# A graph attention layer whose score sums move to TensorE, with one exponential per score

### What does this kernel compute?

```python
h = (x @ W + b).reshape(Bb, Nn, H, D)
a_i, a_j = (a[:D, 0], a[D:, 0])
e_i = jnp.einsum('bnhd,d->bnh', h, a_i)
e_j = jnp.einsum('bnhd,d->bnh', h, a_j)
e = e_i[:, :, None, :] + e_j[:, None, :, :]
e = jnp.where(e > 0, e, 0.2 * e)
e = jnp.where(adj[..., None] > 0, e, NEG)
attn = jax.nn.softmax(e, axis=2)
out = jnp.einsum('bijh,bjhd->bihd', attn, h)
...
x = _layernorm(x + _L0_gnn_ref(x, adj, L0_gnn_W, L0_gnn_b, L0_gnn_a), axis=-1)
x = _layernorm(x + _L1_gnn_ref(x, adj, L1_gnn_W1, ...), axis=-1)
```

### What does the change do?

TensorE projects x with a 128-column matrix in which columns 32h and 32h+1 hold head h's two score vectors. VectorE makes two sides of the result: in `left`, row 32h is e_i and row 32h+1 is ones; in `right`, row 32h is ones and row 32h+1 is e_j (the other 30 rows are zero). A product of the two over the head's 32 rows is e_i + e_j, so the scores stand in PSUM as a whole. Heads 0 and 1 are bent by a ScalarE Prelu and then masked by VectorE; heads 2 and 3 are masked and then bent by VectorE. One exponential per score follows, and the maximum of two exponentials is gone. The scores take four banks of PSUM, and the two tiles share one buffer for transposed weights. The values have three buffers where they had two, and the order of the work on every engine is new.

```diff
-        ejp = ps[0].rearrange("p (h n) -> p h n", h=H)
+        ep = [ps[h // 2 * 3][:, h % 2 * BANK:(h % 2 + 1) * BANK].rearrange("p (t n) -> p t n", t=NT) for h in range(H)]
...
-            def exps(b, q, t, first=False):
-                if t == 0:
+            def bend_scores(b):
+                act.wait_ge(e_ready, b + 1)
+                if b >= 2:
+                    act.wait_ge(pt_ready, 2 * b - 2)
+                dst = em[b % 2].rearrange("p (t h n) -> p t h n", t=NT, h=H)[:, :, 0:2, :]
+                nc.scalar.activation(dst, ps[0].rearrange("p (h t n) -> p t h n", h=2, t=NT), ACT.Prelu,
+                                     alpha=0.2).then_inc(bent_act, 1)
+            def exponentials_of(b, t):
+                if t == 1:
                     act.wait_ge(bias_ready, b + 1)
-                    if not first:
-                        act.wait_ge(pt_ready, 2 * b - 2)
+                    act.wait_ge(bent_dve, b + 1)
                 for h in range(H):
-                    c = slice(t * 1024 + h * N, t * 1024 + (h + 1) * N)
-                    nc.scalar.activation(ex[q][:, c], em[q][:, c], ACT.Exp, bias=l0s[q][:, 4, t, h:h + 1])
-                    last = nc.scalar.activation(em[q][:, c], em[q][:, c], ACT.Exp, scale=0.2,
-                                                bias=l0s[q][:, 5, t, h:h + 1])
+                    c = em[b % 2][:, t * 1024 + h * N:t * 1024 + (h + 1) * N]
+                    last = nc.scalar.activation(c, c, ACT.Exp, bias=negmax[b % 2][:, t, h:h + 1])
                 last.then_inc(exp_done, 1)
-            def copy_weights(b, t, first=False):
+            def copy_weights(b, t):
                 act.wait_ge(pt_ready, 2 * b + t + 1)
-                if not first:
+                if b:
                     act.wait_ge(out_ready, b)
                 nc.scalar.activation(pt[:, :, :, t * P:(t + 1) * P],
-                                     ptp[t][:, :].rearrange("p (j h n) -> p j h n", j=NT, h=H),
+                                     ptp[:, :].rearrange("p (j h n) -> p j h n", j=NT, h=H),
                                      ACT.Copy).then_inc(pt_copied, 1)
-            def copy_sums(b, first=False):
+            def copy_sums(b):
                 act.wait_ge(out_ready, b + 1)
-                if not first:
+                if b:
                     act.wait_ge(rowt_ready, b)
                 nc.scalar.activation(sums, ps[1][:, 512:1024], ACT.Copy).then_inc(sums_copied, 1)
-            def attend(b, q, start=False, end=False):
-                first = start and b == 0
-                exps(b, q, 0, start and b < 2)
-                if not first:
-                    copy_weights(b - 1, 1, start and b == 1)
-                exps(b, q, 1)
-                copy_weights(b, 0, first)
-                if not first:
-                    copy_sums(b - 1, start and b == 1)
-                if not end:
-                    transposed_x(b + 2, q)
-            transposed_x(0, 0)
-            transposed_x(1, 1)
-            attend(0, 0, start=True)
-            attend(1, 1, start=True)
-            for b in range(2, B - 3, 2):
-                attend(b, 0)
-                attend(b + 1, 1)
-            attend(B - 2, 0, end=True)
-            attend(B - 1, 1, end=True)
-            copy_weights(B - 1, 1)
-            copy_sums(B - 1)
+            for b in range(-2, B + 1):
+                if 0 <= b < B:
+                    exponentials_of(b, 1)
+                if 0 <= b - 1 < B:
+                    copy_weights(b - 1, 1)
+                if 0 <= b < B:
+                    exponentials_of(b, 0)
+                if 0 <= b + 1 < B:
+                    bend_scores(b + 1)
+                if 0 <= b - 1 < B:
+                    copy_sums(b - 1)
+                if 0 <= b + 2 < B:
+                    transposed_x(b + 2, b % 2)
+                if 0 <= b < B:
+                    copy_weights(b, 0)
...
-                    last = nc.tensor.matmul(hp[:, t, :], xit[q][:, t * P:(t + 1) * P], w0v[:, :], start=True, stop=True)
-                last.then_inc(hp_ready, 1)
-                if not first:
-                    pe.wait_ge(em_ready, 2 * b)
-                for h in range(H):
-                    last = nc.tensor.matmul(ejp[:, h, :], vjb[:, h, :], xit[q], start=True, stop=True)
-                last.then_inc(ej_ready, 1)
-            def transpose_weights(b, q, t, first=False):
-                pe.wait_ge(pmax_done, 2 * b + t + 1)
-                if not first:
-                    pe.wait_ge(pt_copied, 2 * b + t - 1)
+                    nc.tensor.matmul(hp[:, t, :], xit[b % 2][:, t * P:(t + 1) * P], w0raw, start=True, stop=True)
+                nc.tensor.matmul(vxp, wide_v, xit[b % 2], start=True, stop=True).then_inc(projected, 1)
+            def outer_sums(b):
+                pe.wait_ge(sides_ready, b + 1)
+                if b:
+                    pe.wait_ge(em_ready, 2 * b - 1)
+                    pe.wait_ge(bent_act, b)
+                for t in range(NT):
+                    for h in range(H):
+                        own = slice(32 * h, 32 * h + 32)
+                        last = nc.tensor.matmul(ep[h][:, t, :], left[own, t * P:(t + 1) * P], right[own, :], start=True, stop=True)
+                last.then_inc(e_ready, 1)
+            def transpose_weights(b, t):
+                pe.wait_ge(exp_done, 2 * b + 2 - t)
+                if 2 * b + t:
+                    pe.wait_ge(pt_copied, 2 * b + t)
                 for jt in range(NT):
                     for h in range(H):
                         c = t * 1024 + h * N + jt * P
-                        last = nc.tensor.transpose(ptp[t][:, jt * 512 + h * P:jt * 512 + (h + 1) * P],
-                                                   ex[q][:, c:c + P], ident[:, :])
+                        last = nc.tensor.transpose(ptp[:, jt * 512 + h * P:jt * 512 + (h + 1) * P],
+                                                   em[b % 2][:, c:c + P], ident[:, :])
                 last.then_inc(pt_ready, 1)
...
+            for b in range(-2, B + 1):
+                if 0 <= b - 1 < B:
+                    transpose_weights(b - 1, 1)
+                if 0 <= b + 1 < B:
+                    outer_sums(b + 1)
+                if 0 <= b + 2 < B:
+                    turn_x(b + 2)
+                if 0 <= b - 1 < B:
+                    weighted_sums(b - 1)
+                if 0 <= b < B:
+                    transpose_weights(b, 0)
+                if 0 <= b - 1 < B:
                     sums_to_rows(b - 1)
-                if not end:
-                    project_x(b + 2, q)
-            pe.wait_ge(pick_ready, 1)
-            turn_x(0, 0, True)
-            project_x(0, 0, True)
-            turn_x(1, 1)
-            project_x(1, 1)
-            attend(0, 0, start=True)
-            attend(1, 1, start=True)
-            for b in range(2, B - 3, 2):
-                attend(b, 0)
-                attend(b + 1, 1)
-            attend(B - 2, 0, end=True)
-            attend(B - 1, 1, end=True)
-            transpose_weights(B - 1, 1, 1)
-            weighted_sums(B - 1, 1)
-            sums_to_rows(B - 1)
+                if 0 <= b + 2 < B:
+                    project_x(b + 2)
...
+            v.memset(wide_a, 0.0).then_inc(a_zero, 1)
+            v.tensor_reduce(low, ident[:, 0:P:DH], AX.X, ALU.add)
+            v.tensor_reduce(high, ident[:, 1:P:DH], AX.X, ALU.add).then_inc(select_ready, 1)
...
+            v.tensor_copy(wide_v, ps[1][:, 0:P])
+            v.scalar_tensor_tensor(out=left_bias, in0=ps[1][:, 512:513], scalar=low, in1=high, op0=ALU.mult, op1=ALU.add)
+            v.scalar_tensor_tensor(out=right_bias, in0=ps[1][:, 512:513], scalar=high, in1=low, op0=ALU.mult,
+                                   op1=ALU.add).then_inc(v_copied, 1)
...
+            def sides(b):
+                dve.wait_ge(projected, b + 1)
+                if b:
+                    dve.wait_ge(e_ready, b)
+                v.tensor_scalar(right, vxp, high, right_bias, ALU.mult, ALU.add)
+                v.tensor_scalar(left, vxp, low, left_bias, ALU.mult, ALU.add).then_inc(sides_ready, 1)
+            def values(b):
+                if b >= 3:
+                    dve.wait_ge(out_ready, b - 2)
+                v.tensor_tensor(hval[b % 3], hp, bcast(b0b, [[0, NT], [1, C]]), ALU.add).then_inc(hval_ready, 1)
+            def masked_scores(b, heads):
+                q = b % 2
                 mneg = adjt[:, q, :].bitcast(F32)
-                dve.wait_ge(ej_ready, b + 1)
-                dve.wait_ge(mask_ready, b + 1)
-                if not first:
-                    dve.wait_ge(pmax_done, 2 * b - 2)
+                if heads[0]:
+                    dve.wait_ge(e_ready, b + 1)
+                    dve.wait_ge(mask_ready, b + 1)
+                    if b >= 2:
+                        dve.wait_ge(pt_ready, 2 * b - 2)
+                else:
+                    dve.wait_ge(bent_act, b + 1)
                 for t in range(NT):
-                    for h in range(H):
```

(248 more changed lines are left out.)

16 lines of the change are left out of this document (5 added, 11 removed).

### Where does the old version spend its time?

One profiled execution on the slowest core, in us unless ns is written; L12 is line 12 of the kernel. 1 busy time (PEld: TensorE's weight loads), 2 busy tenths in 40 slices (PEclk: granted clock), 3 DMA queues, 4 the chain that ended last, 5 costly groups with the idle time before them and its releaser, 6 DMA issues.

```text
span 2304.2 us, 35023 instructions
## 1 busy us (share of the span) xinstructions
PE 1992.7 (86%) x12741; PEld 796.4 (35%) x12741; DVE 2118.4 (92%) x2647; ACT 2163.6 (94%) x2988; POOL 48.5 (2%) x50
## 2 busy tenths in 40 slices
PE   5777777999999999999999999998799999999986
PEld 4555553333333333333333333332122222222226
DVE  5888878999999999999999999999899999999976
ACT  5999986999999999999999999999799999999986
POOL 0000000000000000000000000000000000001000
PEclk8999998999999999999999999999899999999997
DMA  4111104444444444444444444444799999999972
GB/s 123 43 42 38 40 22 144 184 181 185 180 185 180 184 180 184 180 184 180 183 181 183 182 182 182 182 183 166 300 360 367 358 362 366 360 367 363 363 269 74
DMA packets 221281, 470.49 MB, mean 204 GB/s; under 512 B 52345, under 2 KB 143289, under 8 KB 196537
## 3 DMA queue, kind: packets, MB, share of 16 engines
q1 hardware_dynamic: 220048, 467.91, 54.8%
q10 hardware_dynamic: 1064, 0.36, 0.1%
HBM read 254.25 MB, written 213.91 MB: 203 GB/s over the span
## 4 chain that ended last, share of the span: by engine, by line
ACT 38%; DVE 29%; issue 22%; PE 9%; DMA 1%; SPq 0%; ACTq 0%; POOLq 0%; POOL 0%; DVEq 0%
DVE diff L1353 10%; ACT hcopy L625 8%; ACT habs L625 8%; ACT yt L630 8%; ACT diff L613 7%; DVE diff L1358 5%; DVE ring L1085 4%; PE banks L784 3%; ACT banks L635 2%; PE banks L794 2%; DVE ring L1103 2%; ACT diff L615 1%; PE banks L870 1%; DVE adjt L1370 1%; PE banks L779 1%
## 5 line engine op out<-in xcount | busy, mean ns | idle before, releaser
L870 PE MATMUL banks<-diff,w1t 128*64 128x512 f32 x5136 | 1205.1, 602 | 129.4 <-ACT hcopy L625 57.3
L1213 DVE TENSOR_TENSOR diff<-ring 128x2048 f32<-128x2048 f32 x352 | 802.7, 2288 | 42.5 <-PE banks L870 42.5
L870 PEld LDWEIGHTS banks<-diff,w1t 128*64 128x64 f32 x5136 | 346.2, 136 | 862.8 <-issue 788.3
L1227 DVE TENSOR_SCALAR diff<-diff 128x2048 int32<-128x2048 int32 x354 | 418.4, 1221 | 0.0
L1353 DVE TENSOR_TENSOR diff<-ring 128x2048 f32<-128x2048 f32 x128 | 294.9, 2304 | 3.5 <-PE banks L870 3.5
L613 ACT ACTIVATE diff<-banks 128x2048 f32<-128x2048 f32 x128 | 238.6, 1864 | 2.8 <-PE banks L885 2.8
L630 ACT ACTIVATE yt<-habs,par 128x2048 f32<-128x2048 f32 x96 | 192.5, 2006 | 3.1
L630 ACT ACTIVATE yt<-hcopy,par 128x2048 f32<-128x2048 f32 x96 | 192.5, 2005 | 3.1
L625 ACT ACTIVATE hcopy<-banks 128x1024 f32<-128x1024 f32 x192 | 193.8, 1018 | 0.6 <-PE banks L870 0.6
L625 ACT ACTIVATE habs<-banks 128x1024 f32<-128x1024 f32 x192 | 193.8, 1018 | 0.3 <-PE banks L870 0.3
L885 PE MATMUL banks<-pick,yt 32*128 32x256 f32 x2560 | 184.9, 403 | 1.0 <-ACT ring L596 1.0
(11 more groups left out here) (215 smaller groups left out, 1931.2 us busy)
## 6 DMA issues: line engine op xcount, KB each, us to landing
kept<-hcopy SPq DMA_DIRECT2D x192, 512.0 KB, 2.9
kept<-habs SPq DMA_DIRECT2D x192, 512.0 KB, 2.9
hcopy<-kept SPq DMA_DIRECT2D x78, 1024.0 KB, 7.0
diff<-kept SPq DMA_DIRECT2D x76, 1024.0 KB, 7.2
habs<-kept SPq DMA_DIRECT2D x38, 1024.0 KB, 7.1
yt<-xrows SPq DMA_DIRECT2D x512, 40.0 KB, 2.0
adjt<-in_adj_dram SPq DMA_DIRECT2D x32, 256.0 KB, 2.8
diff<-in_x_dram SPq DMA_DIRECT2D x32, 128.0 KB, 2.1
```

The lines of the kernel that those rows point to most:

```text
L870: last = nc.tensor.matmul(dst[half * O:(half + 1) * O, bank * BANK:(bank + 1) * BANK], w1t[:, :], src[:, m * BANK:(m + 1) * BANK], start=T ...
L1213: v.tensor_tensor(shaped(diff[:, c % ND, :]), xj, xi_, ALU.subtract).then_inc(sub_done, 1)
L1227: v.tensor_scalar(bits, bits, ABS_BITS, None, ALU.bitwise_and).then_inc(abs_dve, 1)
```

### How fast was the old version?

| | |
|---|---|
| median of 3 runs | 2309.84 us |
| profiled execution, its own time / its span | 2306.48 us / 2304.2 us |
| busy in the span: PE, DVE, ACT | 86%, 92%, 94% |
| busy in 200 to 240 us (attention): PE, DVE, ACT | 29.24, 33.50, 37.35 us of 40 |
| granted TensorE clock in 200 to 240 us | 1.00 of full speed |
| longest waits, 120 to 330 us | PE L817 on ACT L561 29.0 us; PE L810 on ACT L553 23.4; DVE L1085 on PE L784 17.2; ACT L553 on PE L794 12.1 |

### What was predicted before the run?

The prediction took ScalarE to bound the old kernel at 9.83 us a batch and VectorE, at 7.6 us, the changed one; with waits 8.1 us, so 32 times 1.7 us is 55 us off: 2255 us, range 2238 to 2282.

### Did it help?

New time over old: 0.9702, so faster.

The changed kernel takes 2239.19 us (median of 4 runs, 2234.48 to 2242.2) against 2310.08 us of the kernel before on the same chip: a ratio of 0.9702, 95% interval 0.9689 to 0.9714, so 71 us off. ScalarE's table load behind the attention layer starts at 280.46 us where it started at 349.19: 68.7 us, and the two spans differ by 68.6. The whole gain lies in the attention layer.

What follows compares the result with a forecast made beforehand.

Steps and rivals of the forecast that it cites:

- ScalarE bounds it: Attention stage before the change: ScalarE's sixteen exponentials (6.4 us) and PSUM copies set the 9.83 us batch period.
- the eight exponentials' 3.2 us on its path: Attention stage: removing eight exponentials takes 3.2 us a batch off ScalarE, which comes to about 7.1 us with the Prelu.
- The ring that it drew: Attention stage after the change: ScalarE, VectorE and TensorE wait for one another in a loop, 7.1 us before handoffs.
- VectorE as the new bound at 7.6 us: Attention stage after the change: VectorE's work sums to about 7.6 us a batch and becomes the bound.
- 0.5 us for waits: Attention stage after the change: some waits remain beyond VectorE's 7.6 us, making the expected period 8.1 us.
- Other tables for Prelu and Exp, about 2322 us: Attention stage: two table loads of 1.28 us a batch, period about 10.2 us; slower by over 0.2% had chance 0.04.
- Eight products over 32 rows: TensorE in the attention stage: they replace four full products, overlap well, and TensorE stays near 7 us a batch.

### Why the kernel became faster, and why the range held for a wrong reason

The main cause is the place of two short copies in ScalarE's queue, together with the smaller work. Once a batch ScalarE copies the weighted sums out of PSUM; TensorE turns the copied sums before it goes on to its next products, and in the kernel before it stood still for 1.38 us until that copy was done, because ScalarE made it behind the copy of tile 0's weights. The changed kernel makes the copies of the sums and of the turned x first. In the kernel before, this move alone gave 32 us (2307.82 to 2276.02), one exponential without the maximum alone gave 8 us (2307.13 to 2299.5, a single run), and both gave 68 us (2307.82 to 2240.27, a single run) of the 71. The four kernels between old and new order, with the time of the whole and the period of a batch:

| the kernel before, with | both exponentials and the maximum | one exponential, no maximum |
|---|---|---|
| sums copied behind tile 0's weights (as before) | 2307 to 2310 us, 9.83 us | 2299.5 us, 9.61 us |
| sums copied ahead of tile 0's weights | 2276.02 us, 8.95 us | 2240.27 us, 8.08 us |

The changed kernel has 2239.19 us and 7.72 us. The move alone takes 0.88 us off the period, the smaller work alone 0.22, both 1.75. The two help each other: together they take off more than the sum of the two. With the move undone in the changed kernel, it took 2315.1 us; of the 2.4 to 2.5 us a batch that it lost, 1.20 us is the move at the full clock, the rest is time at a lower TensorE clock.

- **"ScalarE bounds it", with the eight exponentials' 3.2 us on its path: wrong, and this is the step that failed.** With eight of the sixteen exponentials left out, the kernel before took 2307.69 us and its period stayed at 9.83 us; ScalarE's busy time fell from 37.35 to 23.95 us of 40. What bounded it was a chain that closes through TensorE's queue: 7.2 us of TensorE's work a batch, and waits of 1.38 us for the copy of the sums, 1.11 us for the copy of tile 1's weights and 0.16 us for VectorE's maximum, each for work that TensorE itself had set going in the same turn. That these add up to 9.83 us shows nothing by itself, since any engine's work and waits do; that the exponentials are outside the chain is shown by the run without eight of them, and that the wait for the sums is in it by the 32 us. The 1.11 us had a way over VectorE beside it, 0.16 us longer. The two long waits stood in the list of waits before (29.0 and 23.4 us from 120 to 330 us), and I took 94% busy for a bound. A busy engine's work can lie in the gaps of another engine's chain. The Trainium skill, "Perfetto Trace Analysis", section Identifying the Most-Contended Engine, says to optimize the engine of highest occupancy first; here that was ScalarE, and halving its exponentials gave nothing, so the measurement decides against it. The Trainium skill, "Perfetto Trace Analysis", section Optimization Strategy, says to find the gaps of the engine that is being optimized, and the semaphore and the instruction that end each; the trace agrees where this is done for TensorE, with the 1.38 us gap: shortened to 0.50 us, it gave 32 us.
- **What the smaller work is worth: the mechanism comes second.** Once the sums are copied early, ScalarE is busy for 40.00 of 40 us at 8.95 us a batch. Only then can the second exponential cost time: with it and the maximum gone the period is 8.08 us. What each of the two is worth there is not shown, since no run with the early copies left out only one.
- **The order of the work on each engine was not in the prediction at all.** It had summed the engines and one ring of waits, and took nothing from where the copy of the sums stands. That the range held was luck to this extent: the same sum fits the changed kernel with the two copies late, and that took 2315.1 us. The ring that it drew (exponentials, copy, exponentials, Prelu, masked sums, maxima, 7.1 us) is not the one that binds: the masked sums of heads 0 and 1 start in the changed kernel's timeline at 203.57 us, right after VectorE's own bend, not after the Prelu, which was done at 202.87.
- **VectorE as the new bound at 7.6 us: nearly right, though its terms do not add up to that.** Two maxima of 1.22 and six operations of 0.17 us off, 1.2 and twice 0.4 us on, make 6.8 us out of the 8.2 that 33.50 busy us of 40 are in a batch of 9.83. Measured are 7.3 us busy a batch (37.89 of 40) and a period of 7.72 us. It is a chain of VectorE's two sides, TensorE's outer sums and the rest of VectorE's work: with the row statistics moved out of the loop the period stayed at 7.72 us (2248.24 us in all, with the statistics at the end) and VectorE's wait for the outer sums grew from 0.21 to 0.60 us.
- **0.5 us for waits: mis-sized.** VectorE waits 0.21 us a batch, so the period was 7.72 and not 8.1 us, and 2239.19 lies at the lower edge of the range of 2238 to 2282.
- **Other tables for Prelu and Exp, about 2322 us: did not come.** The exponentials and the Prelu follow one another with no load between (the Prelu from 201.87 to 202.87, after exponentials from 200.27).
- **Eight products over 32 rows: right.** For both tiles they take 1.15 us, where the four full products took 1.89. They now stand between the transposes of tile 1 and the weighted sums, where TensorE had waited 1.11 us for the copy of the weights; it still waits 0.90 us there, for VectorE's second side. What makes the last step from 8.08 to 7.72 us, these products, the new order or the buffers, no run isolates.

### What carries over to other kernels?

Before pricing work taken off a busy engine, close the chain: follow one period from a row to the same row of the next batch, each step by the wait that ended it, and see whether that work is in it. Work and waits of any engine add up to the period, so that sum names no bound; ask of each wait whether the engine itself set going, in the same turn, what it waits for, and whether another way of the same length runs beside it. Then moving two short copies ahead of a long one can be worth more (32 us here) than halving the exponentials (nothing here). When a change moves both order and work, take each by itself and then both: here they gave 32, 8 and 68 us, and the first needs only a few lines moved.

### What did the runs show of the hardware?

With the sums copied late in the changed kernel, TensorE's clock fell to 1.2 of 2.4 GHz once a batch for most of the stage, though TensorE's gap was only 1.60 us. In the turn shown, its work went on from 198.27 us without a gap to the fall at about 199.9 us; the clock was full again at about 203.4. The same gap was there from 239.04 to 247.96 us with the full clock throughout, so the gap alone does not settle it, and what does is not shown. The kernel before, with gaps of 1.38 and 1.11 us and 7.2 us of work in 9.83, kept the full clock from 200 to 240 us. So an edit that brings back a wait on TensorE can cost more than the wait: in this one run up to 1.28 us a batch of lower clock on top of 1.20.
